# The first tile's code selection started inside the attention's tail, with the layer norm between its rounds

### What does this kernel compute?

```python
x = _layernorm(x + _L0_attn_ref(x, w_q, w_k, w_v, w_o))      # 32 heads, 8 kv heads, causal
x = _layernorm(x + _L0_ffn_ref(x, codebook, idx_gate, idx_up, idx_down))
x = _layernorm(x + _L1_attn_ref(x, ...))
x = _layernorm(x + _L1_ffn_ref(x, ...))

def _layernorm(x, eps=1e-05):
    m = mean(x, -1); v = var(x, -1)
    return (x - m) / sqrt(v + eps)

def _L0_ffn_ref(x, codebook, idx_gate, idx_up, idx_down):    # I = 1376
    Wg, Wu, Wd = (codebook[i].reshape(i.shape[0], -1) for i in (idx_gate, idx_up, idx_down))
    return (silu(x @ Wg.T) * (x @ Wu.T)) @ Wd.T
```

### What does the change do?

Norm 1 is no longer a stage of its own. `norm_stage` hands out its steps (class `Woven`) and the MLP calls them. VectorE splits the codebook, splits the first tile's codes and makes the first two one-hot matrices before its four additions of the attention's last output tiles, one of these steps ahead of each. ScalarE starts the spreads of row numbers once the last head is out. TensorE begins the 20 rounds right behind its last output tile; the transpositions of the norm come after rounds 7 and 11, in banks 4 to 7, where banks 0 to 3 are the rounds'. VectorE does the statistics, normalisation and low parts after its `take` of rounds 0 to 10 and 13 to 16. The loads of the codebook, codes and row numbers wait for the attention's last input product in place of its end; the attention's output operands move to the front of its arena, so that the buffers written early are dead. The moved functions are unchanged but for their arguments.

```diff
+WOVEN_TURNS = (7, 11)
@@ norm_stage
+            def stats_rows(e, i):
+                finished(e, i)
+                e.bn_stats(stats[:, i, :], acc[:, i, :]).then_inc(stat, 1)
...
+            if woven:
+                return Woven(lo, stats_rows, aggregate_half, deviation_half, normalise_rows, turns, highs, low_of)
@@ attention arena
-            w_hi = {k: cut_r(*s) for k, s in W_SHAPE.items()}
-            w_lo = {k: cut_r(*s) for k, s in W_SHAPE.items()}
+            at_hi, at_lo = cut_r(2, GROUP, SEQ), cut_r(2, GROUP, SEQ)
+            w_hi, w_lo = {}, {}
+            for k in "oqkv":
+                w_hi[k], w_lo[k] = cut_r(*W_SHAPE[k]), cut_r(*W_SHAPE[k])
...
-            at_hi, at_lo = cut_r(2, GROUP, SEQ), cut_r(2, GROUP, SEQ)
@@ a_vector, "O"
+                            if tail and "code" in early:
+                                early["code"](e, item[2])
                             e.wait_ge(unit_made, base["unit"] + seen["unit"])
@@ behind the attention
+            norm1 = norm_stage(1, lambda e, i: None, lambda e, i: e.wait_ge(unit_out, a_units), True,
+                               "B" in phases, turn_bank=4, store=out if "B" not in phases else None,
+                               woven="B" in phases)
+            def inputs_left(e):
+                e.wait_ge(unit_made, q_units)
+            def heads_left(e):
+                e.wait_ge(pv_out, KV_HEADS * 8)
@@ mlp, sync
-                    arena_left(e)
+                    inputs_left(e)
+                    e.dma_start(book, book_rows).then_inc(pick["book_loaded"], 16)
                     for p in range(2):
                         load_row_codes(e, 0, p)
-                    e.dma_start(book, book_rows).then_inc(pick["book_loaded"], 16)
@@ mlp, tensor
                     for q in range(ROUNDS):
                         pick_rows(q)
+                        if is_int(t, 0) and q in WOVEN_TURNS:
+                            if q == WOVEN_TURNS[0]:
+                                arena_left(e)
+                            woven.turns(e, WOVEN_TURNS.index(q))
...
+                        if is_int(t, 0) and q == ROUNDS - 2:
+                            e.wait_ge(woven.ready, TILES)
...
-                e.wait_ge(ready, TILES // 2)
                 if coded:
-                    second_half(e, "tensor")
                     gather(0, 0)
@@ mlp, scalar
-                    spread_copies(0, range(PAIRS))
+                    heads_left(e)
+                    spread_copies(0, range(4))
+                    woven.deviation(e, 0)
+                    spread_copies(0, range(4, 6))
+                    woven.highs(e, 0)
+                    spread_copies(0, range(6, 7))
+                    woven.deviation(e, 1)
+                    spread_copies(0, range(7, 9))
+                    woven.highs(e, 1)
+                    spread_copies(0, range(9, PAIRS))
@@ mlp, vector
+            def prepare(e, step):
+                if step == 0:
+                    heads_left(e)
+                    split_book(e)
+                elif step == 1:
+                    split_codes(e, 0)
+                else:
+                    hot(e, 0, step - 2)
+            if coded:
+                early["code"] = prepare
...
                     for p in range(2):
-                        hot(p)
+                        if not is_int(t, 0):
+                            hot(e, t, p)
...
+                    if is_int(t, 0):
+                        arena_left(e)
                     for q in range(ROUNDS):
...
                         take(q)
                         if q % 2 and q // 2 + 2 < PAIRS:
-                            hot(q // 2 + 2)
+                            hot(e, t, q // 2 + 2)
+                        if is_int(t, 0):
+                            norm_beside(q)
...
+                def norm_beside(q):
+                    if q < 2:
+                        woven.stats(e, 2 * q)
+                        woven.stats(e, 2 * q + 1)
+                    elif q == 2:
+                        woven.aggregate(e, 0)
+                    elif q < 5:
+                        woven.normalise(e, 2 * q - 6)
+                        woven.normalise(e, 2 * q - 5)
+                    elif q < 7:
+                        woven.stats(e, 2 * q - 6)
+                        woven.stats(e, 2 * q - 5)
+                        if q == 6:
+                            woven.aggregate(e, 1)
+                    elif q < 9:
+                        woven.normalise(e, 2 * q - 10)
+                        woven.normalise(e, 2 * q - 9)
+                    elif q < 11:
+                        woven.low(e, 2 * q - 18)
+                        woven.low(e, 2 * q - 17)
+                    elif 13 <= q < 17:
+                        woven.low(e, q - 9)
...
-                    split_book()
-                    split_codes(0)
                     gather(0, 0)
```

More of the change, by code:

```diff
@@ L121, in attention_tail, with __init__ @@
         + [("O", 1, t) for t in range(4)]
+class Woven:
+    def __init__(self, ready, stats, aggregate, deviation, normalise, turns, highs, low):
+        self.ready, self.stats, self.aggregate, self.deviation = ready, stats, aggregate, deviation
+        self.normalise, self.turns, self.highs, self.low = normalise, turns, highs, low
 class Counts:
@@ L215, in build, with norm_stage @@
         engines = {k: [] for k in ("sync", "gpsimd", "scalar", "vector", "tensor")}
-        def norm_stage(n, finish, finished, normalise, turn, turn_bank=0, split_turns=False, store=None):
+        def norm_stage(n, finish, finished, normalise, turn, turn_bank=0, split_turns=False, store=None,
+                       woven=False):
             HALF = TILES // 2
@@ L350, in second_half, with aggregate_half, deviation_half, normalise_rows @@
                     e.wait_ge(lo, TILES)
+            def stats_rows(e, i):
+                finished(e, i)
+                e.bn_stats(stats[:, i, :], acc[:, i, :]).then_inc(stat, 1)
+            def aggregate_half(e, half):
+                for i in halves[half]:
+                    e.wait_ge(stat, i + 1)
+                    e.bn_aggr(mean_var[:, i, :], stats[:, i, :]).then_inc(aggregated, 1)
+            def deviation_half(e, half):
+                at = slice(half * HALF, (half + 1) * HALF)
+                e.wait_ge(aggregated, (half + 1) * HALF)
+                e.activation(deviation[:, at], mean_var[:, at, 1], ACT.Sqrt, bias=eps[:]).then_inc(dev, 1)
+            def normalise_rows(e, i):
+                half = i // HALF
+                if i % HALF == 0:
+                    at = slice(half * HALF, (half + 1) * HALF)
+                    e.wait_ge(dev, half + 1)
+                    e.reciprocal(rstd[:, at], deviation[:, at]).then_inc(rs, 1)
+                    e.wait_ge(rs, half + 1)
+                e.tensor_scalar(acc[:, i, :], acc[:, i, :], mean_var[:, i, 0:1], rstd[:, i:i + 1],
+                                ALU.subtract, ALU.mult).then_inc(normed, 1)
+            if woven:
+                return Woven(lo, stats_rows, aggregate_half, deviation_half, normalise_rows, turns, highs, low_of)
             engines["vector"].append(vector)
@@ L756, in build @@
             a_units = cnt.base(KV_HEADS, "unit") + 4
-            x1_ready, second_half1 = norm_stage(1, lambda e, i: None, lambda e, i: e.wait_ge(unit_out, a_units), True,
-                                                "B" in phases, store=out if "B" not in phases else None)
+            last_plan = attention_plan(False, True)
+            q_units = unit_number(last_plan, {"unit": cnt.base(KV_HEADS - 1, "unit")}, ("Q", 7))
+            norm1 = norm_stage(1, lambda e, i: None, lambda e, i: e.wait_ge(unit_out, a_units), True,
[5 more added lines that the diff above has]
+                e.wait_ge(pv_out, KV_HEADS * 8)
         if "B" in phases:
@@ L798, in build, with mlp @@
             engines["gpsimd"].append(gather_gpsimd)
-        def mlp(name, ready, second_half, arena_left, coded):
+        def mlp(name, ready, second_half, arena_left, coded, woven=None):
             if coded:
@@ L1046, in body @@
                         down(t - 1, 1 - par, P, range(TILES // 2 if nxt else 0, TILES))
-                e.wait_ge(ready, TILES // 2)
                 if coded:
-                    second_half(e, "tensor")
                     gather(0, 0)
+                else:
+                    e.wait_ge(ready, TILES // 2)
                 tiles(e, body)
@@ L1133, in body @@
                         part(2, *nxt)
-                e.wait_ge(ready, 1)
                 if coded:
-                    spread_copies(0, range(PAIRS))
+                    heads_left(e)
[8 more added lines that the diff above has]
+                    spread_copies(0, range(9, PAIRS))
                     for k in range(2):
                         part(k, 0, 0, P)
-                second_half(e, "scalar")
+                else:
+                    e.wait_ge(ready, 1)
+                    second_half(e, "scalar")
```

(49 more changed lines are left out.)

### Where does the old version spend its time?

How to read it: one execution, slowest core, us unless ns; L and a number is a source line. 1 busy time by engine, 2 the same in 40 slices (tenths; PEclk the granted TensorE clock), 3 DMA queues, 4 the chain that set the end, 5 groups by cost and what they waited for, 6 DMA issues and landing times.

```text
span 2991.5 us, 61797 instructions
## 1 busy us (share of the span) xinstructions
PE 2882.3 (96%) x21852; PEld 2491.6 (83%) x21852; DVE 2101.7 (70%) x4128; ACT 1376.0 (46%) x2543; POOL 1939.0 (65%) x2054
## 2 busy tenths in 40 slices
PE   7999999999889999999999899999999999999898
PEld 6888888888689998989998688888888888887686
DVE  4676666766676777777776677777777777777756
ACT  3454444544322222212221567776677767676322
POOL 7777777777777777777774566666666666664000
PEclk9999999999999999999999899999999999999899
DMA  3121112111133333333321111111111111110111
GB/s 98 39 45 24 23 38 44 30 31 10 28 91 86 93 84 88 83 85 80 90 80 46 46 53 46 49 42 50 48 42 49 42 53 46 42 49 18 53 53 36
DMA packets 173494, 159.61 MB, mean 53 GB/s; under 512 B 53168, under 2 KB 137264, under 8 KB 173328
## 3 DMA queue, kind: packets, MB, share of 16 engines
q1 hardware_dynamic: 117552, 91.06, 10.3%
q10 hardware_dynamic: 15552, 56.63, 5.5%
q0 software_dynamic: 40224, 9.60, 4.4%
HBM read 150.50 MB, written 6.68 MB: 53 GB/s over the span
## 4 chain that ended last, share of the span: by engine, by line
PE 92%; DVE 6%; ACT 1%; issue 1%; DMA 0%; DVEq 0%; SPq 0%; ACTq 0%
PE bank L401 24%; PE bank L403 23%; PE bank L402 23%; PE bank L970 18%; PE bank L562 2%; DVE bf_code L1226 1%; DVE acc L1145 1%; PE bank L1518 1%; DVE stats L246 1%; PE bank L319 0%; DVE plain_code L1236 0%; ACT plain_a L631 0%; DVE x_lo L236 0%; DVE acc L259 0%; PE bank L954 0%
## 5 line engine op out<-in xcount | busy, mean ns | idle before, releaser
L789 POOL DMA_INDIRECT gathered_rows<-in_codebook_dram,codes_at x1232 | 1224.5, 994 | 376.9 <-issue 375.0
L970 PEld LDWEIGHTS bank<-bf_code 128*128 128x128 bf16 x10560 | 594.2, 98 | 23.9 <-issue 20.1
L970 PE MATMUL bank<-bf_code 128*128 128x128 bf16 x10560 | 603.0, 220 | 10.3 <-DVE bf_code L1226 10.3
L2015 POOL TENSOR_TENSOR rounded_c<-plain_c,rounded_c 128x256 fp32r<-128x256 f32 x448 | 372.0, 860 | 211.8 <-ACT rounded_c L1665 211.8
L401 PE MATMUL bank<-rounded_c 128*128 128x512 f32 (+3 forms) x1152 | 424.5, 368 | 8.7 <-ACT plain_c L1677 4.5
L403 PE MATMUL bank<-rounded_c 128*128 128x512 f32 (+3 forms) x1152 | 417.1, 362 | 0.0
L402 PE MATMUL bank<-rounded_c 128*128 128x512 f32 (+3 forms) x1152 | 416.6, 362 | 0.0
L1097 ACT ACTIVATE fp_code<-plain_code,row_shift 128x1024 f16<-128x1024 int32 x110 | 126.1, 1146 | 349.9 <-DVE bf_code L1226 310.4
L401 PE MATMUL bank<-rounded_a 128*128 128x512 f32 (+3 forms) x768 | 275.9, 359 | 10.7 <-DVE rounded_a L733 8.2
L401 PEld LDWEIGHTS bank<-rounded_c 128*128 128x128 f32 x1152 | 217.8, 189 | 74.9 <-ACT plain_c L1677 28.7
L402 PE MATMUL bank<-rounded_a 128*128 128x512 f32 (+3 forms) x768 | 268.3, 349 | 0.0
(11 more groups left out here) (158 smaller groups left out, 5894.2 us busy)
## 6 DMA issues: line engine op xcount, KB each, us to landing
plain_code<-in_picked_rows_dram ACTq DMA_DIRECT2D x108, 512.0 KB
plain_c<-in_qkv_w_dram SPq DMA_DIRECT2D x96, 256.0 KB, 3.0
gathered_rows<-in_codebook_dram,codes_at POOLq DMA_INDIRECT x1232
plain_a<-in_w_q_dram SPq DMA_DIRECT2D x8, 1024.0 KB, 5.4
plain_a<-in_w_o_dram SPq DMA_DIRECT2D x8, 1024.0 KB, 5.5
plain_c<-in_gate_w_dram SPq DMA_DIRECT2D x32, 256.0 KB, 3.1
plain_c<-in_decay_dram SPq DMA_DIRECT2D x32, 256.0 KB, 2.6
plain_c<-in_out_w_dram SPq DMA_DIRECT2D x32, 256.0 KB, 2.5
```

The costliest lines, as they stand in the source:

```text
L789: e.indirect_dma_start(gathered_rows[0:m, t % 2, k, c * CODE:(c + 1) * CODE], None, codebook, bass.IndirectOffsetOnAxis(ap=codes_at[0:m, t ...
L970: op = e.matmul(banks[G_BANK + q % PICK_RING][:, g * P:(g + 1) * P], row_hot[:, q // 2 % 2, b, at:at + P], part[:, b, :], start=(b == 0 an ...
L2015: op = e.tensor_tensor(cw_lo[g][:, w, :, :].rearrange("p c n -> p (c n)"), src(g)[:, i * HALF_K * P:(i + 1) * HALF_K * P], cw_hi[g][:, w, ...
```

### What were the times without the change?

| | |
|---|---|
| time, median of 3 runs | 2992.86 us (2983.76 to 2993.45) |
| the profiled execution | 2993.34 us, span 2991.5 us, granted TensorE clock 0.983 |
| PE / PEld busy | 2882.3 us (96%) / 2491.6 us (83%) |
| DVE / ACT / POOL busy | 2101.7 us (70%) / 1376.0 us (46%) / 1939.0 us (65%) |
| chain that ended last | PE 92%, DVE 6%, ACT 1%, issue 1% |

### What was predicted before the run?

TensorE was taken as not the limit before the first round (24.6 us gap) and full from there. Gap less transpositions less VectorE's excess, 24.6 - 3.6 - 6 = 15 us gained, gave 2978 us, range 2969 to 2987.

### Did it help?

The kernel now needs 0.67% less time.

The changed kernel takes 2970.53 us (median of 6 runs, 2963.04 to 2972.34) against 2988.65 us before (median of 6, 2983.76 to 2993.45). The ratio is 0.9933, with a 95% interval of 0.9917 to 0.9949: about 20 us faster by the ratio, where the medians are 18.1 us apart and the means 20.0 us. The time lies near the lower end of the predicted range; the gain by the ratio is a third larger than the 15 us forecast. The 2978 us forecast were reckoned from 2992.86 us, the median of three runs; with six runs the kernel before stands at 2988.65 us, 4.2 us lower. The profiled execution took 2972.34 us, its span is 2970.5 us, at a granted clock of 0.986.

The account below looks back on a forecast made before the run.

Parts of the forecast that it names:

- predicted range: Whole kernel: 2969 to 2987 us around 2978 us; faster by over 0.3% given 0.79, within 0.3% 0.17, slower 0.04.
- 15 us forecast: Whole kernel: the time gained, 24.6 us of gap less 3.6 us of transpositions and 6 us for VectorE.
- TensorE's gap of 24.6 us: Between the attention and the first round: all 24.6 us go if the rounds start at 807.4 us.
- 3.6 us for transpositions: Among the rounds: the norm's 32 transpositions come back on TensorE, an estimated 3.6 us for all at full clock.
- VectorE's excess: Rounds with the norm woven in: VectorE's work beyond TensorE's costs 6 us on top of the transpositions.
- the clock of the first rounds: First rounds after the gap: no term for a half clock; TensorE counted as full from 832.01 us.
- 3.5 us of VectorE's time: Each of rounds 0 to 10: 2.3 us of its round work plus 1.2 us of norm, against TensorE's 2.8 us.
- a ring of waits: At each half of the norm: VectorE, ScalarE and TensorE wait for each other, stretching the rounds by 24.6 us and more.
- from there it is full, 2.79 us a round: Rounds of the kernel before, from 832.01 us: 19 rounds in 53.02 us, 55.8 us for all 20.
- The strongest way to the other side: In the rounds: engines wait in a ring, TensorE's clock falls in the gaps, about 2995 us; slower given 0.04.
- The forecast of over 20 us of slack: At the last tile: GpSimd's last load starts at 1609.2 us, its columns turned after 1632.00, so the gain lasts.

### Why was the prediction right in its mechanism and short in its sum?

**The main cause: TensorE's gap of 24.6 us between the attention and the first round is closed.** The attention's last output tile is now followed at once by the first of the 20 rounds, where 24.6 us of norm and preparation (the splitting of codebook and codes and the first one-hot matrix) lay between them. With the stretch from the last output tile to the end of the 20th round as measure, 80.8 us before, each part alone was run on the chip: preparation early but the norm ahead of the rounds 74.2 us (whole kernel 2984.32 us, ratio 0.9977), norm between the rounds but the preparation behind the attention 69.4 us (2976.73 us, ratio 0.9955), both 60.4 us (2970.53 us, ratio 0.9933). The order of the two parts' worth, 6.6 and 11.4 us, follows their length in the chain before, 6.5 us of preparation and 18.1 us of norm, less what the norm costs between the rounds. The loads were early in all three, so what they are worth by themselves was not measured. The whole kernels agree within their noise: by their ratios they are 6.9, 13.4 and 20.0 us faster than 2988.65 us, each with a 95% interval of 4 to 5 us on either side, and the stretches 6.6, 11.4 and 20.4 us shorter.

**The sum of the gain, term by term.** The prediction took 24.6 us away and gave 3.6 us for transpositions and 6 us for VectorE back, 15 us in all. The traces show 24.6 away, 3.5 back for the transpositions, 2.8 back for VectorE's excess, and 2.1 gained on the rounds themselves: 24.6 - 3.5 - 2.8 + 2.1 = 20.4 us. Two terms of the sum failed: VectorE's excess was taken more than twice too large, and the clock of the first rounds was put at nothing.

*VectorE's excess, put at 6 us beyond the transpositions, was 2.8 us.* Two things made it too large. The rate was a little high: 3.5 us of VectorE's time were forecast for each of rounds 0 to 10, and it worked through them, all but full, from 809.32 to 844.10 us, 3.2 us a round. And the sum charged the transpositions and the excess one after the other. But while TensorE transposes for 3.5 us VectorE catches up: TensorE's own time for these eleven rounds and the transpositions is 11 x 2.68 + 3.5 = 33.0 us, only 1.8 us less than VectorE's 34.8 us. VectorE also starts one round, 2.8 us, behind. Yet all rounds up to 11 ran without a pause, on the lead that four banks and the one-hot matrices made early allow. What waited were the second half's transpositions, whose banks come free only with the low parts of the first half. In TensorE's timeline (start us, us, instructions, in brackets the idle time ahead of them and what ended it):

```profile
829.53 10.88 PE L1019 MATMUL bank<-bf_code 128*128 128x128 bf16 x192
841.22 1.23 PE L329 MATMUL bank<-identity,acc 128*128 128x128 f32 x8 [0.81 <-DVE x_lo L246]
843.74 1.23 PE L329 MATMUL bank<-identity,acc 128*128 128x128 f32 x8 [1.29 <-DVE x_lo L246]
```

The idle times, 0.81 and 1.29 us, are 2.1 of the 2.8 us. The rest, 0.7 us, is that the 16 transpositions came in two pieces of 1.23 us, 2.46 us, where the first half's 16 took 1.75 us in one piece. From 845 us on VectorE has time to spare, 17.88 of 21.86 us busy. That VectorE's time makes these pauses, and not a ring of waits between three engines, is shown by two things: VectorE was busy for 11.16 of the 11.30 us from 832.4 to 843.7 us, and with its norm operations cut to 16 columns and every wait kept the stretch fell to 57.58 us, with TensorE busy throughout.

*The rounds were not full in the kernel before.* The step "from there it is full, 2.79 us a round" took 19 rounds in 53.02 us for TensorE's own pace; the prediction reckoned with a half clock for the norm's transpositions, but not for the rounds behind them. A busy engine is not one at full clock. The windows of the kernel before, TensorE alone (length, busy us and matmuls, granted clock, DMA share, GB/s), show what the busy time hides:

```profile
825.60:832.00 6.40, 0.00 (x0) 0.50 0.65 171
832.00:834.00 2.00, 1.99 (x20) 0.50 0.71 230
834.00:836.00 2.00, 2.00 (x21) 0.50 0.87 224
836.00:838.00 2.00, 2.00 (x38) 0.97 0.66 212
838.00:840.00 2.00, 2.00 (x40) 1.00 0.38 116
```

For 4 us it is busy throughout and does 20 matmuls in 2 us, at 1.2 GHz, where it later does 40 at 2.4 GHz. It had nothing to do from 825.6 to 832 us, and from 807.4 to 832 us nothing but the norm's 32 transpositions. At full clock a round is 21.46 / 8 = 2.68 us, so 20 rounds cost 53.7 us, and the kernel before paid 55.7 us. The Trainium skill, "TensorE: Matmul & The Clock Gate", "Part 1: The HAM clock gate", says that the array runs at half rate by default and at full rate once it has been kept busy; the trace agrees, with 0.50 and 1.00. Filling the gap of the kernel before with 144 useless transpositions gave 54.21 us in place of 56.15 for the 20 rounds and one group of four transpositions among them, and a gap of 22.7 in place of 24.6 us. So the clock is the reason and not the loads that land there; and with the norm put back ahead of the rounds the first 2 us of rounds ran at 0.50 too, though almost nothing was being loaded (DMA share 0.08). It also explains why the two parts together give more (20.4 us) than their sum alone (6.6 + 11.4 = 18.0 us): with either part alone a pause is left after which the first rounds are slow again (19 rounds in 52.87 us with the norm ahead of them, the first eight in 23.44 in place of 21.46 us with the preparation behind the attention).

**The strongest way to the other side did not come.** Rounds stretched by a ring of waits and by a falling clock were to eat the 24.6 us; the granted clock stayed at 1.00 over the stretch, and waiting for VectorE cost 2.8 us.

**It lasted to the end, as forecast.** From the end of the 20th round to the end of the kernel it is 2103.3 us before and 2103.6 us after. GpSimd's loads, which run at their own pace from the start, start for the last time at 1606.7 us, and the last tile's first columns are turned at 1613.05 us (1632.00 us before). The forecast of over 20 us of slack was right for the kernel before, 22.8 us; of it 6.4 us are left. That is still enough; by an estimate from these times another gain of this size ahead of the last tile would meet the loads.

### What carries over to other kernels?

Price a pause of TensorE by its length and by the clock behind it: look at the granted clock in windows of a few microseconds on both sides, since a row that shows TensorE busy may be work at half rate. When work of a second engine is put under TensorE's rounds, compare both engines' sums over the whole woven part, transpositions included, and take off the lead that buffers allow, before a per-round excess is added up. Closing a gap completely can be worth more than its parts, as here 20.4 against 18.0 us, because the last piece also keeps the clock.

### What did the runs show of the hardware?

Pauses of 0.81 and 1.29 us among busy rounds left the granted clock at 1.00, while a pause of 7.07 us was followed by 4.4 us at 0.56.

The executions differ by up to 8.6 us before the change is reached: the attention ended between 800.94 and 809.5 us in the six profiles. Over the first 100 us the granted clock was 1.00 in the profile that ended it first, 0.91 in the one that ended it last, and 0.93 in the kernel before and in the changed one. By TensorE's matmuls in these 100 us (426, 402, 398, 392, 387 and 383) the six stand in the order in which their attention ended (800.94, 805.65, 806.48, 807.38, 808.40 and 809.50 us), so the difference arises there. The first 100 us of these two extremes (length, TensorE's busy us and matmuls, granted clock, DMA share, GB/s), the norm ahead of the rounds:

```profile
0.00:100.00 100.00, 78.72 (x426) 1.00 0.32 90
```

and the preparation behind the attention:

```profile
0.00:100.00 100.00, 78.34 (x383) 0.91 0.33 90
```

Two single runs of these kernels may therefore differ by that much whatever the change does; the stretches, which begin behind it, do not carry this difference. What sets the clock at the start was not tried.
